# Attention maxima from 32-row products of the high halves, two heads a launch into two PSUM banks

## The edit

The maxima are taken from the high halves of queries and keys alone, without their stacks: one product contracts the 32 partitions of one head. A launch is two such products, of neighbouring heads, into the two banks, and one reduction on VectorE over both. There are two launches in a slot: one after the second score product, one at the slot's end. The high and low parts are double-buffered, the stacks are not any more. Auxiliary products are issued in two pieces around the fourth score product, and the tasks of `SCHEDULE` are moved.

```diff
+BANKS_Q = 2
 SCHEDULE = {
-    0: ["V0", "V1"], 1: ["SUM3", "NM1"], 2: ["V2"], 3: ["V3"], 4: ["MEAN1_0", "MEAN1_1"], 5: ["O0"], 6: ["O1"],
-    8: ["VAR1_0", "VAR1_1"], 9: ["SUM0"], 10: ["O2"], 11: ["O3"], 12: ["QK0"], 13: ["QK1"], 14: ["MEAN2_0", "MEAN2_1"],
-    15: ["QK2"], 16: ["NM0", "QK3"], 17: ["SUM1"], 18: ["QK4"], 19: ["VAR2_0", "VAR2_1"], 20: ["QK5"], 21: ["W1_0"],
...
+    0: ["V0"], 1: ["SUM3", "NM1"], 2: ["V1"], 3: ["V2"], 4: ["MEAN1_0", "MEAN1_1"], 5: ["O0"], 6: ["O1"], 7: ["V3"],
+    8: ["VAR1_0"], 9: ["SUM0", "VAR1_1"], 10: ["O2"], 11: ["O3"], 12: ["QK0"], 13: ["QK1"], 14: ["QK2"],
+    15: ["MEAN2_0", "MEAN2_1"], 16: ["NM0", "QK3"], 17: ["SUM1"], 18: ["QK4"], 19: ["VAR2_0", "VAR2_1"], 20: ["QK5"],
...
-        parts = [[sb(f"{n}_{p}", [P, KB, T], F16) for p in ("hi", "lo")] for n in ("q", "k")]
-        q_stack = [sb(f"q_stack{i}", [P, HEADS, T], F16) for i in range(2)]
-        k_stack = [sb(f"k_stack{i}", [P, HEADS, T], F16) for i in range(2)]
+        parts = [[[sb(f"{n}_{p}{i}", [P, KB, T], F16) for p in ("hi", "lo")] for n in ("q", "k")] for i in range(2)]
+        q_stack = sb("q_stack", [P, HEADS, T], F16)
+        k_stack = sb("k_stack", [P, HEADS, T], F16)
...
             def take_max(n, i):
-                dve.wait_ge(scores_q_ready, A_UNITS * n + i + 1)
-                nc.vector.tensor_reduce(maxima[:, i // HALVES, i % HALVES:i % HALVES + 1], max_bank(n, i)[0],
-                                        AX.X, ALU.max).then_inc(max_ready, 1)
+                of = units(i)
+                dve.wait_ge(scores_q_ready, LAUNCHES * n + i + 1)
+                nc.vector.tensor_reduce(maxima[:, of[0]:of[-1] + 1], scores_q[:, 0:len(of), :], AX.X, ALU.max
+                                        ).then_inc(max_ready, 1)
...
             # VectorE, a slot of a step
-                    for n, i in maxima_of[:middle]:
-                        take_max(n, i)
-                    early = 0 if s - 1 in GELU else 1
-                    for task in names[:early]:
-                        read_aux(task, b)
-                    for n, i in maxima_of[middle:]:
-                        take_max(n, i)
+                    for n, i in launches[:1]:
+                        take_max(n, i)
...
+                    for which, h in NORMALISE.get(s, []):
+                        if has(b, LAYERNORM_PART[which]):
+                            normalise(b, which, h)
...
+                    for task in names[sums:]:
+                        read_aux(task, b, par)
+                    for n, i in launches[1:]:
+                        take_max(n, i)
...
             # TensorE
             def scores_for_max(n, par, i):
-                h, t, kh = i // (KT * HALVES), i // HALVES % KT, i % HALVES
-                if i % (A_UNITS // GROUPS) == 0:
-                    pe.wait_ge(stack_loaded[h // COL_TILES], 16 * STACK_DMAS * (n + 1))
-                bank, ring = max_bank(n, i)
-                at_least(pe, max_ready, A_UNITS // GROUPS * (GROUPS * n) + i + 1 - ring)
-                mm(bank, q_stack[par][0:STACK, h, t * P:(t + 1) * P], k_stack[par][0:STACK, h, half[kh]], True, True
-                   ).then_inc(scores_q_ready, 1)
+                g = unit_of_max(units(i)[-1])[0]
+                pe.wait_ge(hi_ready, 8 * n + 4 * (g + 1))
+                at_least(pe, max_ready, LAUNCHES * n + i)
+                for bank, u in enumerate(units(i)):
+                    g, j, t, kh = unit_of_max(u)
+                    last = mm(scores_q[:, bank, :], parts[par][0][0][cols[j], g, t * P:(t + 1) * P],
+                              parts[par][1][0][cols[j], g, half[kh]], True, True)
+                last.then_inc(scores_q_ready, 1)
...
             # TensorE, a slot of a step
+                    for j in (0, 1):
+                        if has(b, "attend"):
+                            scores_for_exp(b, s, j)
+                    for n, i in launches[:1]:
+                        scores_for_max(n, n % 2 if isinstance(n, int) else 1 - par, i)
+                    late_times_v(b, par, s)
+                    for task in names[:sums]:
+                        aux_task(task, b, image_of(task, b))
+                    if has(b, "attend"):
+                        scores_for_exp(b, s, 2)
+                    next(split, None)
+                    if has(b, "attend"):
+                        scores_for_exp(b, s, 3)
+                    next(split, None)
+                    for task in names[sums + 1:]:
+                        aux_task(task, b, image_of(task, b))
+                    for n, i in launches[1:]:
+                        scores_for_max(n, n % 2 if isinstance(n, int) else 1 - par, i)
```

More of the change, by code:

```diff
@@ L40 @@
 SCHEDULE = {
[5 rows of a table removed]
-}
[L48 to L51, removed]
[5 rows of a table added]
+}
+SQUARES = {5: [(1, 0)], 6: [(1, 1)], 16: [(2, 0), (2, 1)]}
+PAIR_SUMS = {0: [("mean", 1, 0), ("mean", 1, 1)], 6: [("square", 1, 0)], 7: [("square", 1, 1)], 8: [("mean", 2, 0)],
+             13: [("mean", 2, 1)], 17: [("square", 2, 0), ("square", 2, 1)]}
+NORMALISE = {9: [(1, 0)], 10: [(1, 1)], 20: [(2, 0), (2, 1)]}
 Z_HI = {9: 0, 10: 1}
-Z_LO = {9: 0, 10: 1}
+Z_LO = {10: 0, 11: 1}
 GELU = {26: [0, 1]}
@@ L57 @@
 FIRST_SCHEDULE = {
-    0: ["V0", "V1"], 2: ["V2"], 3: ["V3"], 4: ["MEAN1_0", "MEAN1_1"], 8: ["VAR1_0", "VAR1_1"], 9: ["SUM0"], 11: ["QK0"],
-    12: ["NM1", "QK1"], 14: ["QK2"], 15: ["QK3"], 17: ["SUM1"], 18: ["QK4"], 19: ["QK5"], 23: ["NM0"], 24: ["QK6"],
-    25: ["SUM2"], 26: ["QK7"],
+    0: ["V0", "V1"], 2: ["V2"], 3: ["V3"], 4: ["MEAN1_0", "MEAN1_1"], 8: ["VAR1_0"], 9: ["SUM0", "VAR1_1"],
+    12: ["NM1", "QK0"], 13: ["QK1"], 14: ["QK2"], 15: ["QK3"], 17: ["SUM1"], 18: ["QK4"], 19: ["QK5"], 23: ["NM0"],
+    24: ["QK6"], 25: ["SUM2"], 26: ["QK7"],
 }
-FIRST_JOINS = {12: 1, 23: 0}
+FIRST_JOINS = {11: 1, 22: 0}
 LAYERNORM_PART = {1: "ln1", 2: "mlp"}
@@ L65 @@
 PROLOGUE = LN1 + [f"V{i}" for i in range(4)] + LN1 + ["NM0"]
-PROLOGUE_LAG = 2
-PROLOGUE_AT = {0: ["MEAN1_0", "MEAN1_1"], 14: ["VAR1_0", "VAR1_1"], **{24 + 5 * i: [f"QK{i}"] for i in range(8)}}
+PROLOGUE_AT = {0: ["MEAN1_0", "MEAN1_1"], 7: ["VAR1_0", "VAR1_1"],
+               **{i: [f"QK{n}"] for n, i in enumerate((11, 13, 16, 19, 22, 24, 26, 28))}}
 def at_least(eng, sem, value):
@@ L89, in build @@
     A_UNITS = HEADS * KT * HALVES
-    A_PER_SLOT = A_UNITS // SLOTS
+    LAUNCHES = -(-A_UNITS // BANKS_Q)
+    LAUNCHES_0 = -(-A_UNITS // (GROUPS * BANKS_Q))
     STACK = 3 * D
@@ L93, in build @@
     STACK_DMAS = 6 * COL_TILES
-    assert A_PER_SLOT == COL_TILES and D * COL_TILES == P and STACK == 96 and KB == GROUPS == HALVES == 2 and KT == 8
+    assert BANKS_Q < COL_TILES and D * COL_TILES == P and STACK == 96 and KB == GROUPS == HALVES == 2 and KT == 8
     def unit_of(s):
@@ L124, in tasks, with slot_launches @@
         return [t for s in range(SLOTS) for t in slot_tasks(b, s)]
-    def slot_maxima(b, s):
+    def slot_launches(b, s):
         if not has(b, "next"):
@@ L130, in slot_maxima @@
         if is_first(b):
[L131 to L134, removed]
+            per_slot = (2 * LAUNCHES - LAUNCHES_0) // SLOTS
+            return [divmod(LAUNCHES_0 + per_slot * s + i, LAUNCHES) for i in range(per_slot)]
+        half_step = SLOTS // 2
+        first, count = (0, LAUNCHES_0) if s < half_step else (LAUNCHES_0, LAUNCHES - LAUNCHES_0)
+        at = s % half_step
+        return [(b + 1, i) for i in range(first + count * at // half_step, first + count * (at + 1) // half_step)]
     FULL = len(tasks(1))
@@ L172, in build @@
         scores_t = psum("scores_t", [P, BANKS_T, HALF])
-        scores_q = psum("scores_q", [P, 2, HALF])
+        scores_q = psum("scores_q", [P, BANKS_Q, HALF])
         pv = psum("pv", [P, HALF])
@@ L205, in build @@
         attended = sb("attended", [P, GROUPS, T])
-        maxima = sb("maxima", [P, HEADS * KT, HALVES])
+        maxima = sb("maxima", [P, A_UNITS])
         q_max = [sb(f"q_max{i}", [P, COL_TILES * KT]) for i in range(GROUPS)]
@@ L279, in norms, with unit_of_max, units @@
             return HALVES * layernorms(b, which) + h + 1
[L281 to L288, removed]
+        def unit_of_max(u):
+            g, rest = divmod(u, A_UNITS // GROUPS)
+            rest, j = divmod(rest, COL_TILES)
+            t, kh = divmod(rest, HALVES)
+            return g, j, t, kh
+        def units(i):
+            return range(BANKS_Q * i, min(BANKS_Q * (i + 1), A_UNITS))
         def z1_count(b, h):
@@ L348, in load_image, with stack @@
                 sp.dma_start(x1[:], img[n]).then_inc(x1_loaded, 16)
-            def stack(n, par, g, split):
-                wait_used(sp, *split)
+            def stack(par, g):
                 for row, (qp, kp) in enumerate(((0, 0), (0, 1), (1, 0))):
-                    for dst, src in ((q_stack[par], parts[0][qp]), (k_stack[par], parts[1][kp])):
+                    for dst, src in ((q_stack, parts[par][0][qp]), (k_stack, parts[par][1][kp])):
```

(120 more changed lines are left out.)

9 lines of the change are left out of this document (3 added, 6 removed), and 4 rows, old and new, of the table SCHEDULE.

## The program it belongs to

```python
x_tok = transpose(x.reshape(B, C, H * W), (0, 2, 1))
res = layernorm(x_tok, norm_w, norm_b)
q, k, v = (einsum('bsc,hcd->bshd', res, W) + b for W, b in (Q, K, V))
attn = softmax(einsum('bshd,bthd->bhst', q, k) / sqrt(C), axis=-1)
o = einsum('bshd,hdc->bsc', einsum('bhst,bthd->bshd', attn, v), O_W) + O_b + x_tok
m = layernorm(o, ln2_w, ln2_b)
out = gelu(m @ W1.T + b1, approximate=False) @ W2.T + b2 + o
```

## The kernel as it stood

| | |
|---|---|
| time, median of 3 runs | 2649.45 us (2646.18 to 2659.08) |
| the profiled execution | 2645.46 us, span 2643.6 us |
| mean granted TensorE clock | 0.961 |
| busy: TensorE, VectorE, ScalarE, GpSimd | 92%, 69%, 58%, 71% |
| chain of waits, by engine | PE 66%, issue 10%, POOL 10%, DVE 7%, ACT 6% |
| chain of waits, largest lines | aux_ps 26%, pv 14%, scores_q 14%, scores_t 12%, exp_sum 7% |

### One profiled run, no edit

The page is one execution under the profiler, slowest core; times in us unless marked ns, Lnnn a source line. Parts: engine busy times, 40 slices in busy tenths (PEclk is TensorE's granted clock), DMA queues, the critical chain, the costliest instruction groups (busy, mean ns, idle before and its releaser), DMA issues.

```text
span 2643.6 us, 40723 instructions
## 1 busy us (share of the span) xinstructions
PE 2420.4 (92%) x11856; PEld 820.3 (31%) x11856; DVE 1816.3 (69%) x2799; ACT 1536.3 (58%) x2657; POOL 1872.3 (71%) x563
## 2 busy tenths in 40 slices
PE   5788999899998999999899998999999899999997
PEld 3222323233332332323233332332323233232222
DVE  4887766666766776666676666776666676767664
ACT  2255565565565665665565565665655565566674
POOL 4176876877867877876877867877876877868600
PEclk7899999999999999999999999999999999999999
DMA  3210111111110121111011110021111111110001
GB/s 70 74 41 21 45 41 44 29 25 58 41 57 23 29 62 27 57 41 45 29 25 57 41 58 24 26 65 25 58 41 43 31 25 57 25 57 1 33 1 48
DMA packets 65806, 105.35 MB, mean 40 GB/s; under 512 B 23856, under 2 KB 24624, under 8 KB 65584
## 3 DMA queue, kind: packets, MB, share of 16 engines
q1 hardware_dynamic: 65584, 102.57, 13.7%
HBM read 35.14 MB, written 16.78 MB: 20 GB/s over the span
## 4 chain that ended last, share of the span: by engine, by line
PE 66%; issue 10%; POOL 10%; DVE 7%; ACT 6%; SPq 1%; DMA 0%; POOLq 0%; ACTq 0%; DVEq 0%
PE aux_ps L755 26%; PE pv L755 14%; PE scores_q L755 14%; PE scores_t L755 12%; POOL exp_sum L337 7%; DVE maxima L615 5%; ACT expo L541 3%; POOL pair_sum L323 1%; POOL z_lo L432 1%; ACT pair_sum L478 1%; ACT L578 1%; ACT L546 1%; SPq L358 1%; DVE k_lo L609 0%; ACT aux_ps L481 0%
## 5 line engine op out<-in xcount | busy, mean ns | idle before, releaser
L615 DVE TENSOR_REDUCE maxima<-scores_q 128x1 f32<-128x512 f32 x2010 | 1328.0, 686 | 525.6 <-PE scores_q L755 519.2
L541 ACT ACTIVATE expo<-scores_t 128x512 f32<-128x512 f32 x2048 | 1110.7, 596 | 764.3 <-PE scores_t L755 730.3
L337 POOL TENSOR_TENSOR exp_sum<-exp_sum,expo 128x2048 f32<-128x2048 f32 x300 | 1358.3, 4528 | 56.8 <-ACT expo L541 37.0
L755 PE MATMUL scores_q<-k_stack,q_stack 96*128 96x512 f16 x2010 | 779.0, 388 | 52.3 <-DVE maxima L615 38.0
L755 PE MATMUL scores_t<-q_stack,k_stack 97*128 97x512 f16 x2048 | 700.6, 384 | 37.5 <-ACT expo L541 34.4
L337 POOL TENSOR_TENSOR exp_sum<-expo 128x2048 f32<-128x2048 f32 x60 | 271.9, 4531 | 507.6 <-ACT expo L541 507.6
L755 PE MATMUL pv<-expo,v_tok 128*32 128x512 f32 x4096 | 561.2, 621 | 0.0
L755 PEld LDWEIGHTS scores_q<-k_stack,q_stack 96*128 96x128 f16 x2010 | 195.3, 97 | 776.3 <-DVE maxima L615 467.0
L755 PEld LDWEIGHTS scores_t<-q_stack,k_stack 97*128 97x128 f16 x2048 | 199.8, 99 | 304.9 <-ACT expo L541 108.3
L755 PE MATMUL aux_ps<-pair_sum,mean_ones 128*128 128x512 f32 x256 | 152.9, 685 | 101.7 <-POOL pair_sum L323 101.7
L755 PEld LDWEIGHTS pv<-expo,v_tok 128*32 128x32 f32 x4096 | 81.5, 109 | 241.1 <-issue 213.5
(11 more groups left out here) (91 smaller groups left out, 1965.8 us busy)
## 6 DMA issues: line engine op xcount, KB each, us to landing
x<-in_x_dram SPq DMA_DIRECT2D x16, 1024.0 KB, 4.9
q_stack<-q_hi SPq DMA_DIRECT2D x256, 64.0 KB, 2.0
k_stack<-k_hi SPq DMA_DIRECT2D x256, 64.0 KB, 2.0
y<-in_x_dram SPq DMA_DIRECT2D x16, 1024.0 KB, 5.0
out_dram<-y SPq DMA_DIRECT2D x32, 512.0 KB, 2.8
k_stack<-k_lo SPq DMA_DIRECT2D x128, 64.0 KB, 2.0
q_stack<-q_lo SPq DMA_DIRECT2D x128, 64.0 KB, 2.0
expo<-in_L_conv_W_dram SPq DMA_DIRECT2D x2, 256.0 KB, 4.0
```

What stands on the lines that cost most here:

```text
L337: add(exp_sum[:], first, expo[:, t % RING], ALU.add).then_inc(tiles_added, 1)
L541: nc.scalar.activation(expo[:, s % RING, j, :], scores_t[:, (COL_TILES * s + j) % BANKS_T, :], ACT.Exp, scale=SCALE).then_inc(exp_ready, 1)
L615: nc.vector.tensor_reduce(maxima[:, i // HALVES, i % HALVES:i % HALVES + 1], max_bank(n, i)[0], AX.X, ALU.max).then_inc(max_ready, 1)
L755: return nc.tensor.matmul(dst, lhs, rhs, start=start, stop=stop, skip_group_check=True)
```

## Forecast, written ahead of the run

TensorE, busy 92% of the span, was taken as the limit, now waiting on one shared buffer: 44 us an image, +30 net after idle time, 450 over fifteen images, 3,095 us. Predicted 3,090 us, range 2,850 to 3,240.

## Measured

Slower: a run takes 25.7% more time than it did.

| | before | changed |
|---|---|---|
| time, median | 2648.70 us (2646.18 to 2659.08, 4 runs) | 3332.18 us (3328.07 to 3337.30, 4 runs) |
| ratio, 95% interval | | 1.2572 (1.2534 to 1.2610) |
| span of the profiled execution | 2643.6 us | 3330.7 us |
| mean granted TensorE clock | 0.961 | 0.893 |
| TensorE not busy in the span | 223 us | 778 us |

A forecast was written before the change was run, and what follows sets the result against it.

The forecast's parts named there:

- the sum: Whole kernel: waits less savings and absorbed idle time give +30 us net an image, 450 us over fifteen images, 3,095 us.
- The mechanism: PSUM banks of the maxima: both form one buffer, so a launch waits for the previous reduction, behind VectorE's auxiliary read.
- The reduction of 1,024 elements, estimated at 1.22 us: VectorE's reduction over both banks: 1.22 us, estimated from 0.69 us for 512 elements.
- The wait in a single slot: Second launch to next first launch: 1.6 us without a read, 2.3 with O, W1 or W2, 3.0 with QK.
- the gross sum of 44 us an image: Slot changes over an image: 8 x 2.0 + 12 x 1.3 + 10 x 0.6, plus some 3 us per centring slot.
- What a launch saves: TensorE, per slot: four products of 0.21 us go, two launches of perhaps 0.3 us come, about 0.3 us saved.
- TensorE's 8% of idle time, 13 us an image, is partly absorbed: +30 us net: TensorE over an image: existing idle time of 13 us takes in part of the 44 us loss, leaving +30 us.
- Over fifteen images 450 us: Whole run: the net loss of 30 us an image, counted for fifteen images, gives 450 us and 3,095 us in all.

## Looking back

### Why the prediction was right in direction and wrong in size

It forecast 3,090 us, between 2,850 and 3,240. The time was 3,332 us, 683 above the kernel before where the sum had about 445. The direction and the main cause were right. What failed is the step from the waits to the total: how much of them TensorE's former idle time would absorb, the clock, and the first step.

**The mechanism: right, and the main cause.** The prediction said that the two PSUM banks, filled by one launch and emptied by one reduction, are a single buffer, so that TensorE stands still from each slot's second launch until VectorE has read that slot's auxiliary result and reduced both banks. TensorE's wait for the reductions went from 38.0 to 674.8 us. With the pv block moved ahead of the first launch, so that it fills the wait, the kernel took 2789 us; with the second reduction ahead of the auxiliary read, 3061; with both, 2669, within 0.6% of the kernel before. With two of the products in the wait issued twice, 1,024 more in all, it took 3264 us, less than without them, which excludes TensorE's amount of work. The two moves keep the 32-partition products, the single stacks and the moved tasks, so these are not the cause of the loss either.

**The reduction of 1,024 elements, estimated at 1.22 us: right.** It took 1.221 us.

**The wait in a single slot: near, with errors both ways.** It said 3.0 us from launch to launch with a QK product, 2.3 with an O, W1 or W2 product and 1.6 without a read; 2.77, 2.05 and 1.71 were measured (the last in slots with a V product, where 0.43 us lie between the launch and the start of the reduction, for which it had 0.3). An O slot went from 4.56 to 5.62 us, +1.06 where +1.3 was forecast, a QK slot from 4.18 to 5.92, +1.74 for +2.0. The two slots of an image that centre for a layer norm waited 2.70 us from launch to launch, too little for the 3 us more that each was given. Three of the four slots that sum the exponentials, counted with 1.6 us, took 2.85 to 2.93. With the measured lengths the gross sum of 44 us an image becomes 8 x 1.8 + 12 x 1.1 + 2 x 1.7 + 3 x 1.9 + 7 x 0.7 = 42 us (an estimate), so the waits were not what was mis-sized. That an image lost 41 us in all is partly luck for the gross sum: the loss has other parts, of both signs, told below.

**What a launch saves: too large, without harm to the sign.** It counted 0.3 us for each of two launches in place of 0.86 for four products, and so saved some 0.3 us a slot. The pair does run at once, 0.32 us to the next instruction, but between full-height products 0.1 us more goes by before it: 0.42 us, the time of two products. Beside the pv block, which has such a step of its own, a launch adds 0.32. So two launches save about 0.12 us a slot, as the kernel with both moves shows where nothing waits: 4.43 us in an O slot, 4.56 before. The Trainium skill, page "TensorEngine Tiling (Array Packing)", section "Tiling Modes", says that a change of the tiling mode drains the engine; the traces agree, with 0.1 us at each change. With one such product at a time, eight changes a slot, the kernel took 3052 us although the long waits were gone.

**The term that failed: "TensorE's 8% of idle time, 13 us an image, is partly absorbed: +30 us net".** The net was +41 us in each of 13 steady images, 11 more than the sum had, 143 us in all. The 13 us are 8% of the whole time over 16 images, start-up included; a steady image took 159 us and had only 10 us of idle time. Its sources, over the 13 steady images before and after (engine, line and what it waited for: us, times, longest):

```profile
PE aux_ps L755 <- POOL pair_sum L323: 86.0, 26, 4.3
PE scores_t L755 <- ACT expo L541: 24.2, 26, 1.2
PE scores_q L755 <- DVE maxima L615: 14.0, 30, 1.3
```

```profile
PE scores_q L751 <- DVE maxima L615: 528.4, 411, 2.1
PE scores_t L751 <- ACT expo L539: 26.1, 40, 0.9
PE aux_ps L751 <- DVE z L601: 15.6, 13, 1.2
PE scores_t L751 <- issue: 8.8, 5, 2.0
```

The waits for GpSimd's pair sums, 86 us, were absorbed; the waits for ScalarE stayed, and others came. So 5 us an image were absorbed, where the sum took 14 off (44 to 30). The same images as stretches, before and after (length, then busy time of TensorE first; the clock is the third number from the end):

```profile
304.00:2366.00 2062.00, 1933.55 (x9595) 662.09 (x9593) 1418.54 (x2236) 1242.52 (x2159) 1594.00 (x467) 0.96 0.14 40
```

```profile
419.00:3014.00 2595.00, 2016.49 (x9594) 590.55 (x9594) 1357.67 (x1404) 1281.01 (x2158) 1590.35 (x467) 0.92 0.11 32
```

TensorE's idle time grew by 450 us (waits for the maxima +514, all others -64) and its busy time by 83 us, with as many products. The sum left the clock out. The granted clock has two levels here, 2.4 and 1.2 GHz, so a mean of 0.96 says that 8% of the time, 13 us an image, went at the lower level, and 0.92 says 16%, 32 us. Work at half the speed loses half of that time: 6 and 16 us, 10 us an image more, 130 us in all. This is an estimate, from rounded clocks. Where a pv block falls into such a stretch, the changed kernel's timeline shows it:

```profile
1688.79 0.39 PE L751 MATMUL scores_q<-k_hi,q_hi 32*128 32x512 f16 x2 [1.84 <-DVE maxima L615]
1689.11 1.80 PE L751 MATMUL pv<-expo,v_tok 128*32 128x512 f32 x8
1690.84 0.61 PE L751 MATMUL scores_t<-q_stack,k_stack 97*128 97x512 f16 x1
```

This pv block takes 1.73 us to the next instruction; at the full clock it takes 1.0. It stands behind the third of three QK slots with a wait of 1.84 us each; behind the first two the pv block took 1.0 us, so a single wait does not lower the clock each time. The Trainium skill, page "TensorE: Matmul & The Clock Gate", section "A second HAM failure mode: psum-queue depth-cycling", describes short idle times between groups of matmuls, from cycling through PSUM banks, that send the clock back and forth; the means of 0.92 and 0.96 and the row above agree. Filling part of the waits with repeated products raised the mean clock of the whole run from 0.893 to 0.927 and made the kernel 68 us faster, so the clock is a real part of the loss. That run shows what its own filling gave back, not the whole of it.

**"Over fifteen images 450 us": wrong for the first step.** The prediction took the first step as an ordinary image. There three launches share a slot instead of two, and the last two follow each other with no product between them:

```profile
256.32 0.39 PE L751 MATMUL scores_q<-k_hi,q_hi 32*128 32x512 f16 x2
259.18 0.61 PE L751 MATMUL scores_q<-k_hi,q_hi 32*128 32x512 f16 x2 [2.47 <-DVE maxima L615]
```

The first step lost 100 us, not 30 (265 us against 165): TensorE's idle time rose by 58 us (18.9 to 76.5) and its busy time by 42 (146.1 to 188.5) with no more products, at a granted clock of 0.70 against 1.00. The first pv block, behind the first image's maxima, came 15 us later. With both moves the first step still takes 220 us. No run separates the serial launches from the clock there. The 143 us of the steady images, 70 of the first step and 15 ahead of it make 228 of the 238 us by which the sum of 445 us fell short.

### What to carry to other kernels

Two PSUM banks that are filled by one launch and released by one reduction are one buffer: ask what stands between one launch and the next on the producer, and what stands ahead of the reduction on the consumer, and put the longest independent block (here 1.0 us of pv) into the first and nothing into the second. Idle time can absorb a new wait only where the two meet: take it from the steady loop and by what each wait is for, not from the average of the span. Where a change makes TensorE stand still again and again, here for 0.8 to 2.5 us, add slower products to the sum of the waits, and cost the start-up and the first iteration by their own order of work. Running two small products at once is worth only what is left after the 0.1 us for each change of partition rows, here 0.12 us of 0.86 a slot.

### What the runs showed of the hardware that was not expected

- A product on 32 partitions and 128 columns next to one on 97 or 128 partitions costs 0.1 us at each change, into it and out of it (0.32 us from start to start, 0.21 without a change). The pv products on 128 partitions and 32 columns pay it too: 0.3 us lies between the starts of the last full-width product and of pv. Between a pair of 32-partition products and pv there is no more than one such step (0.32 us), so a pair beside pv pays one change less.
- Two 32-partition products on different quarters of the partitions, into different banks, take the time of one: 0.32 us to the next instruction for the pair as for the single one.
- More products can mean less time: 1,024 products added to a kernel that waits took off 68 us (3332 to 3264 us), with the mean granted clock at 0.927 instead of 0.893.
